# VectorE adds the two row halves of y, and TensorE transposes 64x128 blocks, in one transformer block on one core

## The diff under test

The sum on VectorE, seven transposes and one product on TensorE.

ScalarE copies only the lower 64 rows of the two banks to the first 64 rows of `y_nat`. VectorE then adds the upper 64 rows of the banks to them (`add_y`), and only this releases `y_copied`. `turn_y` turns eight 64x128 blocks against a 64x64 unit matrix: the first as an fp32 product, the other seven as transposes. The diff also shows where `add_y` stands in VectorE's order.

```diff
--- before.py
+++ after.py
@@ -300,7 +300,7 @@
         pt_done, pt_hi, pt_lo = sem("pt_done"), sem("pt_hi"), sem("pt_lo")
         pv_done, o_hi, o_lo = sem("pv_done"), sem("o_hi"), sem("o_lo")
         x1_hi, x1_lo = sem("x1_hi"), sem("x1_lo")
-        y_copied, abs_summed = sem("y_copied"), sem("abs_summed")
+        y_low, y_copied, abs_summed = sem("y_low"), sem("y_copied"), sem("abs_summed")
         yt_done, y_hi, y_lo = sem("yt_done"), sem("y_hi"), sem("y_lo")
         lt_done, lt_copied = sem("lt_done"), sem("lt_copied")
         router_mm, router_exp, picked_mm = sem("router_mm"), sem("router_exp"), sem("picked_mm")
@@ -831,8 +831,8 @@
                 if b > 0:
                     wait_turned(k, b - 1)
                 for c in range(NC):
-                    mm = pe.matmul(banks[:, TB[1], c * T:c * T + T], y_nat[:, c * P:c * P + P],
-                                   cst[:, C_TWO:C_TWO + T], start=True, stop=True)
+                    turn = pe.transpose if c else (lambda out, x, unit: pe.matmul(out, x, unit, start=True, stop=True))
+                    mm = turn(banks[:, TB[1], c * T:c * T + T], y_nat[0:T, c * P:c * P + P], ident[0:T, 0:T])
                 mm.then_inc(yt_done, 1)
 
             def wait_turned(k, b):
@@ -1213,7 +1213,8 @@
 
             def copy_y(b, done, pair):
                 act.wait_ge(gemm_done, done)
-                copy(y_nat, banks[:, pair[0]:pair[0] + 2, :].rearrange("p a n -> p (a n)")).then_inc(y_copied, 1)
+                low = banks[T:2 * T, pair[0]:pair[0] + 2, :].rearrange("p a n -> p (a n)")
+                copy(y_nat[0:T, :], low).then_inc(y_low, 1)
 
             def turned_y(k, b):
 
@@ -1517,6 +1518,12 @@
                                 ot_hi[r, m, :].rearrange("p (n t) -> p n t", n=NP))
                 ins.then_inc(o_lo, 1)
 
+            def add_y(count, pair):
+
+                y = banks[0:T, pair[0]:pair[0] + 2, :].rearrange("p a n -> p (a n)")
+                dve.wait_ge(y_low, count)
+                dve.tensor_tensor(y_nat[0:T, :], y, y_nat[0:T, :], ALU.add).then_inc(y_copied, 1)
+
             def turned_y(k, b):
                 dve.wait_ge(y_hi, k.batch + (b + 1))
                 dve.wait_ge(abs_summed, k.batch + (b + 1))
@@ -1659,6 +1666,8 @@
             def project(pos0, blk, batch, use, split_next):
 
                 for j, (b, n) in enumerate(WO):
+                    if j == NWO - 1:
+                        add_y(blk * BB + 1, YB)
                     lo_piece(pos0 + j + 3, (j + 3) % RING)
                     if b != "o":
                         continue
@@ -1716,6 +1725,7 @@
                         .then_inc(drained[f % 2], 1)
 
                 if k.last:
+                    add_y(k.batch + BB, SB)
                     turned_y(k, BB - 1)
                 else:
                     softmax_sum(k.slab + (NC - 1))
@@ -1775,8 +1785,11 @@
 
                 if last:
                     turned_y(k, 0)
+                    add_y(k.batch + 2, SB)
                     for b in range(FIRST, BB):
                         for c in range(NC):
+                            if c == 0 and b > FIRST:
+                                add_y(k.batch + b, adapter_banks(k, b - 1)[0])
                             ahead((b - FIRST) * NC + c)
                             if c == 4:
                                 turned_y(k, b - 1)
@@ -1791,6 +1805,8 @@
                     slab = k.slab + m
                     if m >= NWOVEN:
                         off = slab_pos(m)
+                        if m == NWOVEN:
+                            add_y(k.batch + BB, YB)
                         softmax_sum(slab - 1)
                         rotate(0, k.pos + (off + 1))
                         rotated_lo(slab, 0, k.use[0] + (2 * m + 2))
@@ -1808,6 +1824,8 @@
                         continue
                     for w, piece in enumerate(order(m)):
                         off = slab_pos(m) + w
+                        if piece == "q" and m > 0:
+                            add_y(k.batch + (m + FIRST), YB)
                         ahead(off)
                         if piece == "q":
                             if m > 0:
```

## The computation

```python
x = x + attention(x @ cond_weights[ids_0], Wq, Wk, Wv, Wo)   # 16 heads of 64, rotary, causal
y = einsum("bij,bkj->bik", x, adapter_w[ids_1])              # the adapter: a 1024x1024 matrix per batch
ratio = mean(abs(y[:, 19:])) / (mean(abs(y[:, :19])) + 1e-8) # per batch
scores = softmax(concat([y, ratio]) @ gate_w + gate_b)       # 3 experts, 2 are used
x = x + sum over the top 2 of score * expert(y)              # tanh, gelu, silu: y @ w1 + b1, act, @ w2 + b2
```

## The kernel as it stood

| what | value |
|---|---|
| time, median of 3 runs | 2148.29 us (2145.66 to 2150.85) |
| profiled execution: its own time | 2146.39 us |
| profiled execution: span | 2144.3 us |
| TensorE busy | 2068.7 us (96%) |
| VectorE busy | 1442.4 us (67%) |
| ScalarE busy | 1023.0 us (48%) |
| GpSimd busy | 386.1 us (18%) |
| chain that ended last | PE 65%, DVE 12%, issue 7%, ACT 6%, POOL 5% |

### Its profile

The page is one execution under the profiler, slowest core; times in us unless marked ns, Lnnn a source line. Parts: engine busy times, 40 slices in busy tenths (PEclk is TensorE's granted clock), DMA queues, the critical chain, the costliest instruction groups (busy, mean ns, idle before and its releaser), DMA issues.

```text
span 2144.3 us, 36250 instructions
## 1 busy us (share of the span) xinstructions
PE 2068.7 (96%) x11448; PEld 1775.7 (83%) x11448; DVE 1442.4 (67%) x1738; ACT 1023.0 (48%) x1366; POOL 386.1 (18%) x214
## 2 busy tenths in 40 slices
PE   8999899999999999999999999999999999889998
PEld 7887787788889888878889988877878997668898
DVE  3666777886556676877656767787664575765466
ACT  3343555554324455655434435565442453773234
POOL 2453024343000002344100001433400000000000
PEclk8999999999999999999999999999999999999999
DMA  4222655562274775564338485655326548775654
GB/s 155 79 69 78 210 188 203 187 208 79 82 239 150 229 256 186 189 210 161 99 117 251 156 276 199 214 187 203 112 89 216 167 163 280 269 272 148 222 171 128
DMA packets 227713, 380.54 MB, mean 177 GB/s; under 512 B 81956, under 2 KB 147540, under 8 KB 225492
## 3 DMA queue, kind: packets, MB, share of 16 engines
q1 hardware_dynamic: 223828, 369.38, 52.4%
q0 software_dynamic: 1248, 8.44, 1.0%
q10 hardware_dynamic: 2464, 0.56, 0.1%
HBM read 344.77 MB, written 33.55 MB: 176 GB/s over the span
## 4 chain that ended last, share of the span: by engine, by line
PE 65%; DVE 12%; issue 7%; ACT 6%; POOL 5%; DMA 3%; SPq 2%; DVEq 0%; ACTq 0%; POOLq 0%
PE banks L708 19%; PE banks L710 18%; PE banks L709 18%; DVE w_lo_t L1442 5%; POOL scratch L660 3%; PE banks L816 3%; PE banks L817 2%; ACT w_hi_t L1144 2%; PE banks L834 1%; DVE row_max L1494 1%; DVE scratch L1490 1%; POOL raw L650 1%; SPq L580 1%; DVE row_sum L1498 1%; POOL raw L649 1%
## 5 line engine op out<-in xcount | busy, mean ns | idle before, releaser
L1442 DVE TENSOR_TENSOR w_lo_t<-raw,w_hi_t 128x1024 fp32r<-128x1024 f32 x552 | 714.5, 1316 | 73.3 <-ACT w_hi_t L1144 70.0
L1144 ACT ACTIVATE w_hi_t<-raw 128x1024 fp32r<-128x1024 f32 x552 | 565.8, 1054 | 242.0 <-PE banks L710 214.9
L708 PE MATMUL banks<-ha_hi,w_hi_t 128*128 128x512 f32 (+1 forms) x1536 | 564.0, 367 | 5.7 <-DVE scratch L1475 2.4
L710 PE MATMUL banks<-ha_hi,w_lo_t 128*128 128x512 f32 (+1 forms) x1536 | 555.9, 362 | 0.0
L709 PE MATMUL banks<-ha_lo,w_hi_t 128*128 128x512 f32 (+1 forms) x1536 | 555.9, 362 | 0.0
L708 PEld LDWEIGHTS banks<-ha_hi,w_hi_t 128*128 128x128 f32 x1536 | 289.8, 189 | 57.4 <-issue 9.0
L710 PEld LDWEIGHTS banks<-ha_hi,w_lo_t 128*128 128x128 f32 x1536 | 289.8, 189 | 40.8
L709 PEld LDWEIGHTS banks<-ha_lo,w_hi_t 128*128 128x128 f32 x1536 | 290.0, 189 | 37.8
L708 PE MATMUL banks<-yy,w_hi_t 128*128 (+1 forms) x768 | 259.1, 337 | 2.1 <-ACT scratch L1287 1.5
L709 PE MATMUL banks<-yy,w_hi_t 128*128 (+1 forms) x768 | 257.0, 335 | 0.9 <-issue 0.9
L710 PE MATMUL banks<-yy,w_lo_t 128*128 (+1 forms) x768 | 256.9, 334 | 0.0
(11 more groups left out here) (148 smaller groups left out, 2790.1 us busy)
## 6 DMA issues: line engine op xcount, KB each, us to landing
raw<-in_adapter_w SPq DMA_DIRECT2D x232, 512.0 KB, 4.3
raw<-in_w SPq DMA_DIRECT2D x192, 512.0 KB, 3.4
qk_land<-in_wq SPq DMA_DIRECT2D x32, 512.0 KB, 5.0
qk_land<-in_wk SPq DMA_DIRECT2D x32, 512.0 KB, 5.8
raw<-in_wv SPq DMA_DIRECT2D x32, 512.0 KB, 4.2
raw<-in_wo SPq DMA_DIRECT2D x32, 512.0 KB, 4.9
y_dram<-yy SPq DMA_DIRECT2D x32, 512.0 KB, 6.2
yy<-y_dram SPq DMA_DIRECT2D x32, 512.0 KB, 6.9
```

The source lines that it names most:

```text
L708: pe.matmul(dst, l_hi, r_hi, start=start, stop=False)
L710: return pe.matmul(dst, l_lo, r_hi, start=False, stop=stop)
L1144: return act.activation(dst, src, ACT.Copy)
L1442: return dve.tensor_tensor(dst, src, hi.bitcast(F32), ALU.subtract)
```

## Timing with the edit

Change in run time: +1.0%.

The changed kernel took 2170.18 us (median of 4 runs, 2158.43 to 2179.38) against 2146.97 us before in the same comparison: a ratio of 1.0103, 95% interval 1.0080 to 1.0127. The profiled execution has a span of 2168.5 us, 24.2 us more than before.

A forecast was written before the change was run, and what follows sets the result against it. The prediction took TensorE, busy 96% of the span, to bound most of the kernel. Its terms, -15 + 3 + 3 + 3 + 0.5 = -5.5 us, gave 2142.5 us, range 2132 to 2152.

The forecast's parts named there:

- A turn takes 1.1 us of TensorE instead of 1.95: Turn of y, 32 times in TensorE's order: 0.24 + 7 x 0.12 = 1.1 us, 0.85 us less.
- The 18 turns in the slabs lie where TensorE limits, so they give 15 us back: Woven slabs, six turns in each of three blocks, TensorE limiting: 18 x 0.85 = 15 us less.
- The addition lies mostly in VectorE's slack, 3 us in the slabs: Added operation some 1.3 us each, 42 us in all, mostly in slack; about 3 us left to VectorE in woven slabs.
- At a block start TensorE waits 1.3 us longer and gets most of it back: +1 us in each of three blocks: Block start, turn of batch 1: TensorE waits about 1.3 us for the addition, shorter turns return most; +1 us per block.
- The last block's adapters lose 3 us, the last turn 0.5 us: Last block: six additions, up to 8 us more VectorE work, counted +3 us; last turn waits for its addition, +0.5 us.
- The way named for a slower end: Strongest slower case: VectorE limits last block fully (+8 us), additions delay low parts in woven slabs (+13 us); about 2157 us.

## Looking back

### Why the prediction was wrong

It forecast 2142.5 us, 5.5 us faster, with a range of 2132 to 2152 us. The kernel took 2170.18 us, 1.0% more than before (ratio interval 1.0080 to 1.0127).

The main cause is the addition on VectorE and where it stands in VectorE's order, not the transposes. With the transposes and no addition (and the part of y that it adds left out) the kernel took 2130.02 us, 0.9% less than before; with the addition and fp32 products in place of the transposes it took 2205.57 us, 2.6% more. The addition costs in two places, in spans of 2144.3 us before and 2168.5 us after: +16.4 us at the three block starts, where the first two turns of y lie beside the mixing of the next block's tokens, and +11.7 us in the woven slabs, the stretches of attention that have an adapter's work between their products.

- *A turn takes 1.1 us of TensorE instead of 1.95.* Right in kind, and better than that: in a slab the turn's products and transposes ran from 410.55 to 411.41, 0.86 us, where the old turn took 1.90. At the half clock of the block starts it took 1.4 us.
- *The 18 turns in the slabs lie where TensorE limits, so they give 15 us back.* This step failed first. TensorE is busy 30.85 of a slab's 31.66 us before, but VectorE's chain sets that length: 26.2 us of its work, and waits for ScalarE and GpSimd, the longest of them 2.88 us for the softmax, which VectorE itself had started with the row maximum. With turns that are shorter and no addition the slabs shortened by 1.6 us of 452.0, not by 15. With one subtraction of 0.68 us less on VectorE in each, they went to 31.07 us. A busy share of 97% had been taken for a limit.
- *The addition lies mostly in VectorE's slack, 3 us in the slabs.* The slack is there, but not where the addition was put, and this is the second step that failed. An operation of its size, 1.21 us, that nothing waits for, at the change's place in the slabs, made them 34.0 us long (2188.21 us in all); put behind the next low part (VectorE's subtraction for a piece of the weights) at 15 of the 18 places it cost nothing that can be measured (2151.24 us, ratio 1.0011, 0.9995 to 1.0028). At the change's place it pushes that low part into GpSimd's softmax pass, and the low part takes 2.93 us instead of 1.22; TensorE then waits for it. The Trainium skill, "GPSIMD Engine Reference", section "8. Key points", says that GpSimd shares its SBUF interfaces with VectorE and that instructions of VectorE with two SBUF inputs contend with it. The trace agrees: the low part reads two operands from SBUF and slows down, while the addition, which has one operand from PSUM, takes 1.21 us beside the same pass. The order of the two starts counts as well: before, the low part began 0.16 us ahead of the pass and took 1.22 us. In the change TensorE also waits up to 1.9 us at a slab's end for the addition itself, and behind seven of these 15 waits the clock fell to 0.50 for 3.4 us. A slab without such a fall took 32.4 us instead of 31.66, so 0.7 us of a slab come without the clock and 0.5 to 1.0 us more with it; how the 0.7 us divide between the wait and the late low part was not measured apart. Moving the addition ahead of the softmax took away the wait, the late low part and the falls, and gave no gain (slabs 466.6 us): the softmax then started 1.1 us later.
- *At a block start TensorE waits 1.3 us longer and gets most of it back: +1 us in each of three blocks.* The wait was there, and shorter than forecast; what it led to was left out: the starts took +5.2, +6.5 and +4.7 us. TensorE waited 0.73, 0.54 and 0.59 us for the addition, and then its granted clock was 0.50 (1.2 GHz) for 17.1, 20.5 and 13.7 us, where the kernel before kept 1.00 (2.4 GHz). The fall of the clock was in no term of the sum, and this is the third step that failed. With the first of the two additions one low part earlier, the clock was low for 6.8, 6.8 and 13.7 us, and the starts shortened by 2.7, 4.2 and -0.1 us, in step with it. In the third of these starts the clock fell although TensorE waited for no addition, so what in the change makes it fall stays open. The Trainium skill, "TensorE: Matmul & The Clock Gate", section "Part 4: PE-mode transpose", says that the full clock does not engage for transposes; by that the transposes would be to blame. Here the trace does not agree: the same 224 transposes without the addition left the clock at 1.00 in the mixing, and the addition without transposes brought it to 0.50 there.
- *The last block's adapters lose 3 us, the last turn 0.5 us.* No run shows either term. The adapters took 75.4 us up to the last turn instead of 74.6, and what follows it 229.9 instead of 231.9, but in three runs that leave the adapters of the last block as before they took 78.2 to 82.4 us. Without the addition they took 69.6 us, less than in any of these, so the premise that shorter turns bring nothing there was probably wrong too.
- *The way named for a slower end*, additions that delay low parts in the slabs (+13 us) and a last block that VectorE limits (+8 us), 2157 us in all: its first half happened, with +11.7 us in the slabs, its second is not seen, and the clock at the block starts was missing in it. The 15 us taken off in the same sum were not there to be taken.

### What to carry to other kernels

Before work is moved off an engine that is 96% busy, look in one period of the loop for the engine that waits mostly for what its own earlier work set going; here that was VectorE, in the slabs, and the move put more work onto it. Where an operation is added to an engine with gaps, read in the timeline what it pushes aside: in this kernel an operation of 1.21 us for which nothing waits cost 1.8% ahead of a low part and nothing behind it. Whether the addition itself, for which TensorE waits, would be cheap at that later place was not tried. A semaphore that a free engine had raised early becomes late when an engine that runs behind has to raise it: in one slab ScalarE was done at 416.4 us, the addition at 422.3. And look at the clock where TensorE waits: at the block starts the waits were 0.5 to 0.7 us, and the half clock behind them held for 14 to 21 us.

### What the runs showed of the hardware that was not expected

The granted clock stayed at 0.50 through 17 us in which TensorE was busy without a gap (80 instructions, 128-column products and the turns), and was 1.00 again only after the 512-column products that follow had begun (at 290.9; full clock from 293.1); the same products at full clock before the change kept it. What decides when it rises was not tried.

Nor does the length of a wait alone decide when it falls. In the kernel before TensorE waited 0.71 to 0.87 us for ScalarE at the end of the mixing and kept a clock of 1.00 in all three blocks; with the operation in the slabs alone the same waits, of 0.71 to 0.87 us, were followed by no fall in the first block and by a fall of 3.4 us in the other two. At the slab ends of the change waits of 1.8 us were followed by a fall in seven cases and by none in five; waits of 2.2 us, with the operation in the slabs alone, in all 15. Stretches at half clock of 6.8 us or more that begin in the mixing came in all twelve block starts of the four runs that have the addition there, and in none of the 15 of the five runs without it. So the addition brings them; that a wait of TensorE for it, 0.5 to 0.9 us, does so alone is not shown, and in one of the twelve there was no such wait.
